# Weighted one-hots of the node block: 24 two-scalar operations instead of two tensor products

## The diff under test

The one-hot of the upper part is no longer made for all 8 tiles by one comparison and then multiplied by the three parts of the weight in one product. For each tile and each part one `tensor_scalar` compares the block numbers with the tile's column and multiplies by the tile's weight part: 24 operations of 25 columns, all ahead of the other one-hots of the half. The weight parts are read from a new f32 copy, `degree_f`, made once before the pass. The semaphore between the two old operations is gone.

```diff
-        degree_rest, _ = carve(stage_mem, 0, [T, 1])
+        degree_rest, end = carve(stage_mem, 0, [T, 1])
+        degree_f, _ = carve(stage_mem, end, [T, 3])
...
                         if key == "rel":
-                            dve.tensor_tensor(onehot_hi[h][:, :, :],
-                                              iota_row[:, 0:NB].unsqueeze(1).to_broadcast([P, H, NB]),
-                                              col_hi[:, cols].unsqueeze(2).to_broadcast([P, H, NB]),
-                                              ALU.is_equal).then_inc(hi_ready, 1)
+                            for u in range(H):
+                                t = it * (2 * H) + (h * H + u)
+                                for k in range(3):
+                                    dve.tensor_scalar(hi_parts[h][:, u, k * NB:(k + 1) * NB], iota_bf[:, 0:NB],
+                                                      col_hi[:, bass.ds(t, 1)], degree_f[:, bass.ds(t, 1), k],
+                                                      ALU.is_equal, ALU.mult)
...
                             o.then_inc(keys_read, 1)
-                            dve.wait_ge(hi_ready, it * 2 + h + 1)
-                            dve.tensor_tensor(hi_parts[h].rearrange("p t (k b) -> p t k b", k=3),
-                                              onehot_hi[h].unsqueeze(2).to_broadcast([P, H, 3, NB]),
-                                              degree_parts[:, cols, :].unsqueeze(3).to_broadcast([P, H, 3, NB]), ALU.mult)
                         split_last(key, it, h).then_inc(onehot_ready[key], 1)
...
             split_columns(col_weight, degree_parts, degree_rest)
+            then(dve.tensor_copy(degree_f, degree_parts))
```

More of the change, by code:

```diff
@@ L357, in gnn_kernel @@
         prod_ready = sem("prod_ready")
-        hi_ready = sem("hi_ready")
         scores_ready = sem("scores_ready")
```

## What the kernel has to compute

```python
deg = jax.ops.segment_sum(edge_weight, src, num_segments=n)      # used by the third layer
hw = jnp.einsum('nd,rdf->rnf', features, weight_r)
msg = hw[etype, src] / deg_dst[dst][:, None]                     # first layer
M = jax.ops.segment_sum(msg, dst, num_segments=N)
```

## Where the time went without the edit

| | before |
|---|---|
| median of three executions | 2907.01 us |
| the profiled execution | 2905.05 us |
| its span | 2903.1 us |
| TensorE busy | 1462.1 us (50%) |
| VectorE busy | 927.0 us (32%) |
| GpSimd busy | 1282.5 us (44%) |
| ScalarE busy | 338.7 us (12%) |

### Profiler output for the unedited kernel

How to read it: one execution, slowest core, us unless ns; L and a number is a source line. 1 busy time by engine, 2 the same in 40 slices (tenths; PEclk the granted TensorE clock), 3 DMA queues, 4 the chain that set the end, 5 groups by cost and what they waited for, 6 DMA issues and landing times.

```text
span 2903.1 us, 41835 instructions
## 1 busy us (share of the span) xinstructions
PE 1462.1 (50%) x12585; PEld 1003.2 (35%) x12595; DVE 927.0 (32%) x2741; ACT 338.7 (12%) x625; POOL 1282.5 (44%) x1278
## 2 busy tenths in 40 slices
PE   3344444444414555546551010000688868786899
PEld 2333433333313344334331000000566643333554
DVE  5544545455542222222220120000455550003233
ACT  2000101001001111111110000000121210001232
POOL 2656566565475666666657777776000000000000
PEclk8555555555555555555555555555555559998899
DMA  5334343343203222222220000000000028884775
GB/s 182 115 115 138 105 131 110 125 138 106 60 1 83 60 63 66 60 60 63 63 58 11 1 1 1 0 1 0 0 0 0 0 104 337 324 340 161 231 253 175
DMA packets 159760, 278.78 MB, mean 96 GB/s; under 512 B 44398, under 2 KB 94634, under 8 KB 153322
## 3 DMA queue, kind: packets, MB, share of 16 engines
q1 hardware_dynamic: 119658, 236.94, 23.7%
q0 software_dynamic: 40064, 41.32, 6.2%
HBM read 221.87 MB, written 56.29 MB: 96 GB/s over the span
## 4 chain that ended last, share of the span: by engine, by line
PE 35%; issue 26%; another core or an unknown queue 20%; DVE 11%; DMA 5%; DVEq 1%; POOL 0%; SPq 0%; ACT 0%; POOLq 0%
PE acc L783 10%; PE work L814 10%; DMA big<-pairs_by_src 4%; PE acc L823 3%; PE acc L1050 3%; PE work L1064 3%; PE work L823 2%; PE acc L786 2%; DVE hot_ring L1175 2%; DVE big L1187 2%; DVE hot_ring L1177 1%; DVE part_ring L1146 1%; DVE rest L1140 1%; DVE hot_ring L1191 1%
## 5 line engine op out<-in xcount | busy, mean ns | idle before, releaser
L783 PE MATMUL acc<-part_ring,hot_ring 128*128 128x64 bf16 x4992 | 537.4, 237 | 564.9 <-issue 505.7
L578 POOL DMA_INDIRECT row_ring<-relation_rows,idx_ring x416 | 441.8, 1062 | 322.6 <-issue 171.6
L783 PEld LDWEIGHTS acc<-part_ring,hot_ring 128*128 128x128 bf16 x4992 | 319.6, 116 | 645.0 <-issue 614.2
L578 POOL DMA_INDIRECT row_ring<-attention_rows,idx_ring x416 | 407.7, 980 | 263.4 <-issue 124.5
L814 PE MATMUL work<-attend_mem,hot_ring 128*128 x2496 | 357.7, 230 | 304.3 <-issue 285.0
L589 POOL DMA_INDIRECT pairs_by_src<-dup_val,idx_by_src x416 | 422.5, 1016 | 162.1 <-issue 134.6
L814 PEld LDWEIGHTS work<-attend_mem,hot_ring 128*128 128x128 bf16 x2496 | 259.1, 104 | 403.7 <-issue 351.3
L1175 DVE TENSOR_SCALAR hot_ring<-iota_bf,col_local 128x256 bf16<-128x256 bf16 x832 | 214.3, 289 | 13.1 <-DVE rest L1140 9.4
L1371 DVE TENSOR_TENSOR msg<-work,row_ring 128x512 f32<-128x512 f32 x52 | 35.8, 689 | 507.3 <-remote 284.0
L786 PE MATMUL acc<-ones_bf,hot_ring 128*128 128x1 bf16 x832 | 157.0, 189 | 63.8 <-issue 63.5
L786 PE MATMUL acc<-stage_mem,hot_ring 128*128 x832 | 156.4, 188 | 62.7 <-issue 62.7
(11 more groups left out here) (274 smaller groups left out, 1670.5 us busy)
## 6 DMA issues: line engine op xcount, KB each, us to landing
big<-pairs_by_src SPq DMA_DIRECT2D x50, 1536.0 KB, 9.6
pairs_by_src<-zeros SPq DMA_DIRECT2D x25, 1792.0 KB
big<-pairs_by_src SPq DMA_DIRECT2D x42, 1024.0 KB, 5.1
big<-key_rows SPq DMA_DIRECT2D x52, 512.0 KB
hot_ring<-local_rows SPq DMA_DIRECT2D x52, 256.0 KB
big<-pairs_by_src SPq DMA_DIRECT2D x10, 1280.0 KB, 8.5
row_ring<-relation_rows,idx_ring POOLq DMA_INDIRECT x416
pairs_by_src<-dup_val,idx_by_src POOLq DMA_INDIRECT x416
```

Source lines behind the costliest of these rows:

```text
L578: pool.indirect_dma_start(ring[h][:, u, 0:width], None, table, bass.IndirectOffsetOnAxis(ap=idx_ring[h][:, u:u + 1], axis=0),).then_inc(ga ...
L783: m = pe.matmul(there[:, w * D:(w + 1) * D], hot, parts[h][:, u, k * D:(k + 1) * D], start=False, stop=False, skip_group_check=True)
```

## Forecast, written ahead of the run

The first pass was taken as bound by the loop of gathers and VectorE's release in half 0: 26 steps times 3.3 us gave 86 us, some 5 us more came at the ends, so 2998 us, range 2955 to 3060.

## Timing with the edit

The kernel now needs 3.5% more time.

The changed kernel takes 3014.41 us (median of 9 executions, 2987.82 to 3022.26) against 2908.76 us for the kernel before (10 executions beside it): 105.7 us more, a ratio of 1.0346 with a 95% interval of 1.032 to 1.0373. The profiled execution spans 3016.4 us against 2903.1 us.

A forecast was written before the change was run, and what follows sets the result against it.

The forecast's parts named there:

- The loop: First pass over the edges, 26 steps: gathers, about 3 us until half 0 starts, VectorE down to the release, next run.
- The price of one operation: VectorE's 24 added operations of 25 columns: 0.15 us each, between 0.11 and 0.20, so 3.6 us added.
- The net delay ahead of the release: VectorE's half 0: 3.3 us net added before it frees the gathered rows; 2.6 us net in the half.
- The sum: First pass: 26 times 3.3 gives 86 us; the last half and the copy of the degree parts some 5 us more.
- Half 0 and half 1: The two halves of a step: VectorE's work before half 0's release lengthens every step; half 1 has some 3 us of slack.
- The slack: VectorE's half 1: some 3 us, since the second eight gathers queue behind the first eight; used up at 0.20 us an operation.
- The way to a faster kernel: TensorE's half 0 and its gathers land before the large write: step about 25 us, kernel about 2830 us; faster given 0.06.

## Looking back

### Why the prediction was right, and where its steps were off

**The main cause.** VectorE frees the gathered rows in the middle of a half; that release starts GpSimd's run of 16 gathers, and the next step opens just behind the end of the run, as a rule 3.2 to 4.1 us behind the start of its last gather before the change and 2.6 to 5.1 us after it. The change puts 4.73 us of small operations ahead of the release. In the trace the first gather comes 8.05 us behind the start of the half that opens a step, before 3.49 us; the step grows from 28.0 to 32.3 us on the mean, 26 times, and the pass ends 111.3 us later of 113.3 us in all. Two runs show that this is the cause and not the added work as such. In the kernel before, the release moved 1.43 us later with no instruction added gave 2944.45 us against 2913.08, 1.2 us a step. And with the 24 operations reading fixed columns, which frees them of register work, the kernel took 3033.49 us with them ahead of the release and 2931.39 us with them behind it. What ties the opening of a step to the end of the run is seen only in part: in 10 of 21 openings of the changed kernel it is TensorE's last product in the buffer, in the other 11 a signal that the profile calls "remote", probably the landing of the gathered rows, which no row shows.

**The loop**, from the run of gathers to the opening half, its release and the next run, was named correctly: slower by 91 us was forecast, at 2998 us in a range of 2955 to 3060; 3014.41 us was measured, 105.7 us more than before.

**The price of one operation was too low.** The prediction took 0.15 us from start to start, with 0.20 as its upper end, from a one-scalar operation of 256 columns that takes 0.19 us. It is 0.197 us. A tenth of the columns saved nothing, and register work is not the reason, since with fixed columns it is 0.196 us. The net delay ahead of the release is therefore 4.57 us (4.99 us from the start of the masked product to the first wide one-hot, before 0.42 us) and not 3.3, and the half grows by 3.87 us and not by 2.6. The Trainium skill, "Perfetto Trace Analysis", section "Optimizing Scalar/DVE Operations", gives each operation a fixed overhead and says that grouping into larger operations can help where the engine is saturated. The trace agrees on the overhead: one product over 600 columns took 0.69 us and 24 operations over the same 600 took 4.73. VectorE was not saturated, at 32% busy; grouping counts here because the operations stand ahead of the release.

**The delay is not paid in full.** The sum took each microsecond ahead of the release as one of the step. 26 times 4.57 is 119 us, and 105.7 were measured; the release alone, moved by 1.43 us, cost 1.2 us a step by the measured times and 1.3 us by its trace. The trace of the changed kernel shows where the rest goes. In 20 of its 24 whole steps VectorE opens behind the run of gathers, and these take 32.7 us on the mean, 4.7 us more than the 28.0 before: the whole delay. The other four are two pairs, 25.8 and 35.3 us, 26.6 and 34.3 us, in which one half (at 188.79 and at 318.00 us) opens while the gathers still run; they take 30.5 us on the mean. So the low price and the full payment missed in opposite directions, and the total came closer than its terms.

**Half 0 and half 1.** The prediction said that half 0 is the one ahead of the run, and that half 1 has 3 us of slack. Slack belongs to whichever half comes second. With the 24 operations in half 1 alone the halves changed roles, the long one opened nearly every step, and the kernel took 2992.79 us, 80 us more than before; in half 0 alone it took 3025.63 us. The slack itself was about as stated: in the changed kernel the second release comes 11.94 us behind the first (620.80 to 632.74 us), before 7.21 us (633.83 to 641.04 us), and of these 4.7 us GpSimd waits 1.3 us more in the middle of its run (1.61 us where it had waited 0.30), so 3.4 us were slack.

**Only what stands ahead of the release was counted as costly**, and that is not so here for work that falls into the run of gathers. Moved behind the release as they are, the 24 operations leave the kernel at 3018.57 us: they fall into the run of gathers, where they take 9.70 us in place of 4.73, and VectorE itself, with halves of 15.9 us, becomes the loop.

**The way to a faster kernel** by gathers landing ahead of the large write did not come about as a rule; the trace has two steps of about that length (25.8 and 26.6 us), each followed by a long one (35.3 and 34.3 us).

### What to carry to other kernels

Find the event in the middle of an engine's work that lets the next run of transfers start, and count an edit by how much it puts ahead of that event in the part that opens the loop; a busy share of 32% said nothing of it. Price small VectorE operations by the shortest start-to-start seen, not by their columns: one product over 600 columns (0.69 us) against 24 pieces of 25 (4.73 us). Before work is moved behind the release, look whether other engines already stand still for "issue" there, because it can then cost more than it did, as the 24 operations did with 9.70 us in place of 4.73.

### What the runs showed of the hardware beyond what was expected

While GpSimd issues indirect gathers back to back, the queues of the other engines slow down. In the changed kernel TensorE's products of one tile each (L791) come about 0.7 us apart until shortly behind the start of the fifth gather (627.19 us), and then 1.5 to 4.5 us apart until 1.7 us behind the end of the last (642.94 to 643.88 us). TensorE's timeline, the rows of L791:

```profile
626.82 0.19 PE L791 MATMUL work<-big 128*128 x1
...
627.51 0.19 PE L791 MATMUL work<-big 128*128 x1
...
631.83 0.19 PE L791 MATMUL work<-big 128*128 x1
...
634.21 0.20 PE L791 MATMUL work<-big 128*128 x1
...
638.74 0.21 PE L791 MATMUL work<-big 128*128 x1
```

VectorE with the 24 operations behind the release shows the same: its first long stall comes 0.4 to 0.8 us behind the start of the fifth gather (399.42 us), the last ends at 406.00 us, 1.9 us behind the end of the last gather (403.17 to 404.11 us). Operations between which registers move suffer most (171.6 us of stalls against 52.1 us with fixed columns), but not they alone. By the Trainium skill, "Runtime: NRT & Kernel Launch", section "Instruction fetch mechanics", a loop's branch out of the fetched window brings a stall for an instruction transfer; the profile's two instruction queues moved 38 packets in the kernel before and 39 after, in 104 halves of the two passes, so the packets that it records don't show such a transfer in each. What the gathers hold up in the other queues stays open.
